# Feed-forward as one stream of chunks, weight bits ORed during attention, a tile's statistics placed elsewhere

### What does this kernel compute?

```python
def rms(x, w):
    return x * rsqrt(mean(x * x, -1) + 1e-6) * w

def attention(x):                         # 32 heads, 8 key/value heads, 64 wide
    q, k, v = rms(x @ wq.T, q_norm), rms(x @ wk.T, k_norm), x @ wv.T
    scores = q @ k.T / 8 + alibi_slope * dist      # dist = key - query, kept where -256 <= dist <= 0
    return softmax(scores) @ v  @ wo.T             # heads joined before wo

def feed_forward(x):                      # 1408 hidden, weights are -1, 0 or 1
    g, u = (x @ gate_w.T) * gate_s, (x @ up_w.T) * up_s
    return ((silu(g) * u) @ down_w.T) * down_s

x = x + layernorm(attention(layernorm(x)))
x = x + layernorm(feed_forward(layernorm(x)))
```

### What was edited?

Four things are changed.

- The test for low parts works on the raw weights: in each of the eleven attention iterations that carry a tile, three blocks of 128x512 are loaded and ORed as int32 into `used_bits` (units 19, 20 and 21). The low 16 bits are masked after attention. So the answer is there before batch 0, all four batches are in the branch, and the pass of VectorE that counted is gone.
- The feed-forward is one unrolled list of slots: 11 chunks for each batch, and two slots that transpose the next batch's z, behind chunks 7 and 8. Bank pairs go by slot. The last down product of a batch comes behind gate and up of the next batch's first chunk, and scaling, statistics and normalisation of a finished batch behind the next batch's chunks 0, 1 and 2. z has its statistics behind chunk 4 and its normalisation behind chunk 5.
- In the last batch all 11 chunks of gate and up run first (the hidden values are kept in place of used gate weights), then the down product token tile by token tile, each finished and stored by itself.
- In attention, a tile's output projection begins two units later (`START` 2 to 4), and its statistics and normalisation move from the end of the iteration and unit 2 to units 3 and 5 of the next.

```diff
-START = 2
+START = 4
+STATS_AT, NORM_AT = 3, 5
+BITS_AT = (19, 20, 21)
+Z_AT = (7, 8)
+def feed_forward_slots():
+    slots = []
+    for m in range(B):
+        for c in range(IC):
+            slots.append(("chunk", m, c))
+            if m < B - 1 and c in Z_AT:
+                slots.append(("z", m + 1, Z_AT.index(c)))
+    return slots
...
@@ sync
+            def load_bits(t):
+                at_least(sp, bits_ready, PARTS * t)
+                hold(sp)
+                for part, w in enumerate((gateT, upT, downT)):
+                    flat = w.rearrange("(p a) n -> p (a n)", p=P).rearrange("p (k c) -> k p c", c=D)
+                    sp.dma_start(f_bits[:, part], flat[bass.ds(t, 1)].rearrange("a p c -> p (a c)")).then_inc(bits_loaded, DMA)
...
                     load_residual(t)
+                    load_bits(t)
...
+            sp.wait_ge(z_normed, TT)
+            load_z(z_in, 1, z_loaded)
             for j in range(3, len(PIECES)):
                 load_piece(j)
+            for m in range(1, B):
+                sp.wait_ge(z_normed, TT * m + TT)
+                load_z(z_in, m - 1, res_loaded)
+                store_out(m - 1)
+                load_z(z_in, min(m + 1, B - 1), z_loaded if m + 1 < B else res_loaded)
...
@@ vector
+            def gather_bits(t, part):
+                dve.wait_ge(bits_loaded, DMA * PARTS * (t + 1))
+                at_least(dve, bits_ready, PARTS * t + part)
+                hold(dve)
+                new, used = (a.bitcast(mybir.dt.int32) for a in (f_bits[:, part], used_bits[:]))
...
+                    nc.vector.tensor_tensor(used, used, new, ALU.bitwise_or).then_inc(bits_ready, 1)
...
-                    if u == START and tile is not None and not (isinstance(tile, int) and tile == 0):
-                        norm_y(tile - 1, bank[7])
-                if tile is not None:
-                    stats_y(tile, bank[7])
+                    if tile is not None and not (isinstance(tile, int) and tile == 0):
+                        if u == STATS_AT:
+                            stats_y(tile - 1, bank[7])
+                        if u == NORM_AT:
+                            norm_y(tile - 1, bank[7])
+                    if tile is not None and u in BITS_AT:
+                        gather_bits(tile, BITS_AT.index(u))
...
-                nc.vector.tensor_tensor(lo, src, hi.bitcast(F32), ALU.subtract).then_inc(lo_ready, 1)
-                dve.wait_ge(lo_ready, j + 1)
-                nc.vector.tensor_scalar(src, lo.bitcast(F32), 0.0, 0.0, ALU.not_equal, ALU.add,
-                                        accum_out=lo_counts[:, j:j + 1]).then_inc(f_ready, 1)
+                nc.vector.tensor_tensor(lo, src, hi.bitcast(F32), ALU.subtract).then_inc(f_ready, 1)
...
+                if m and c == 0:
+                    dve.wait_ge(down_done, IC * m)
+                    for i in range(TT):
+                        scale_y(m - 1, i)
+                if m and c == 1:
+                    layer_stats(m - 1, ys_ready, TT * m, [y_s[:, i] for i in range(TT)], f_stats, f_moments, f_var)
+                if m and c == 2:
+                    for i in range(TT):
+                        layer_norm(m - 1, y_s[:, i], y_s[:, i], i, f_rstd, f_normed)
+                if m < B - 1 and c == 4:
+                    stats_z(m + 1)
+                if m < B - 1 and c == 5:
+                    norm_z(m + 1)
...
@@ tensor
+            def feed_forward(exact):
+                for slot, (kind, m, c) in enumerate(SLOTS):
+                    at = 2 * (slot % 2)
+                    banks_read(slot)
+                    if kind == "z":
+                        transpose_z(m, (at, at + 1), (2 * c, 2 * c + 1))
+                        continue
+                    gate_and_up(m, c, at, exact)
+                    if c and m < B - 1:
+                        down(m, c - 1, exact)
+                    if m and c == 0:
+                        down(m - 1, IC - 1, exact)
+                for i in range(TT):
+                    pe.wait_ge(ys_ready, TT * (B - 2) + i + 1)
+                    for c in range(IC):
+                        if i == 0:
+                            pe.wait_ge(h_ready, IC * (B - 1) + c + 1)
+                        mm = down_tile(B - 1, c, i, exact)
+                    mm.then_inc(down_done, 1)
+            with pe.If(lo_used == 0):
+                feed_forward(exact=True)
+            with pe.Else():
+                feed_forward(exact=False)
```

More of the change, by code:

```diff
@@ L69 @@
 CONSTANTS = 6
+LOW_BITS = 0xFFFF
+PARTS = 3
+BITS_AT = (19, 20, 21)
 def projection_schedule():
@@ L302, in piece, with hidden @@
             return (src, *(gu[at // PIECE][:, part, :, g] for part in range(2)))
+        def hidden(m, c):
+            if m < B - 1:
+                return [h[:, (IC * m + c) % 2].rearrange("p (i t) -> p i t", i=TT) for h in (h_hi, h_lo)]
+            cols = slice(P * (c % PIECE), P * (c % PIECE) + P)
+            return [gu[c // PIECE][:, part, :, 0, cols] for part in range(2)]
         block = ctx.enter_context(nc.Block())
@@ L584, in attend @@
                     finish_o(n - 1, q - 1, 1, i)
+                    if i == TT // 2 and tile is not None and not (isinstance(tile, int) and tile == 0):
+                        inverse_root(1, y_var, tile, y_rstd)
                 make_bias(n, q, 1)
@@ L624, in _, with add_z @@
                 add_residual(t)
[L628 to L633, removed]
+            def add_z(m, i):
+                pool.wait_ge(f_normed, TT * m + i + 1)
+                nc.gpsimd.tensor_tensor(out=y_s[:, i], in0=y_s[:, i], in1=z_in[:, i], op=ALU.add).then_inc(f_sum, 1)
+            for m in range(B - 1):
+                inverse_root(TT, z_var, m + 2, z_rstd)
                 inverse_root(TT, f_var, m + 1, f_rstd)
@@ L636, in feed_forward @@
                 for i in range(TT):
[L637 to L642, removed]
+                    add_z(m, i)
+            pool.wait_ge(res_loaded, DMA * B)
+            for i in range(TT):
+                inverse_root(1, f_var, B + i, f_rstd)
+                if i < TT - 1:
+                    add_z(B - 1, i)
         @block.scalar
@@ L783, in finish_tile, with round_zT @@
                     round_oT(t, m, TAIL_BANKS)
-            def round_zT(m):
-                for kc in range(KC):
+            def round_zT(m, banks, chunks):
+                for kc, at in zip(chunks, banks):
                     act.wait_ge(zT_psum, KC * m + kc + 1)
-                    nc.scalar.activation(zT_hi[:, kc], bank[kc][:], ACT.Copy).then_inc(zT_hi_ready, 1)
+                    nc.scalar.activation(zT_hi[m % 2][:, kc], bank[at][:], ACT.Copy).then_inc(zT_hi_ready, 1)
             def round_piece(j):
@@ L797, in _ @@
                 if k == 0:
-                    round_zT(0)
+                    round_zT(0, range(KC), range(KC))
                 if k in (1, 2):
@@ L805, in _ @@
             act.wait_ge(scales_loaded, 3 * DMA)
[L807 to L826, removed]
+            for slot, (kind, m, c) in enumerate(SLOTS):
+                at = 2 * (slot % 2)
+                if kind == "z":
+                    if c == 0:
+                        at_least(act, gu_psum, 2 * IC * (m - 1))
+                    round_zT(m, (at, at + 1), (2 * c, 2 * c + 1))
+                    continue
+                C = IC * m + c
+                act.wait_ge(gu_psum, 2 * C + 1)
+                at_least(act, h_ready, C)
+                nc.scalar.activation(hid[:], bank[at][:], ACT.Silu, scale=gate_sc[:, c:c + 1]).then_inc(silu_ready, 1)
+                act.wait_ge(hid_ready, C + 1)
+                if m < B - 1:
+                    at_least(act, down_done, C - 1)
+                nc.scalar.activation(hidden(m, c)[0], hid[:].rearrange("p (i t) -> p i t", i=TT), ACT.Copy).then_inc(h_hi_ready, 1)
+                if m == 0 and c + 3 < len(PIECES):
+                    if c == 0:
+                        act.wait_ge(z_stored, DMA * B * TT)
+                    round_piece(c + 3)
         @block.vector
@@ L1006, in norm_z, with split_zT @@
             def norm_z(m):
+                at_least(dve, out_stored, DMA * (m - 1))
                 for i in range(TT):
-                    layer_norm(m, z_in[:, i], z_in[:, i], i, z_rstd, z_normed)
-            def split_zT(m):
-                for kc in range(KC):
+                    layer_norm(m, y_s[:, i], z_in[:, i], i, z_rstd, z_normed)
+            def split_zT(m, banks, chunks):
+                for kc, at in zip(chunks, banks):
                     dve.wait_ge(zT_hi_ready, KC * m + kc + 1)
-                    nc.vector.tensor_tensor(zT_lo[:, kc], bank[kc][:], zT_hi[:, kc].bitcast(F32), ALU.subtract).then_inc(zT_ready, 1)
+                    nc.vector.tensor_tensor(zT_lo[m % 2][:, kc], bank[at][:], zT_hi[m % 2][:, kc].bitcast(F32), ALU.subtract).then_inc(zT_ready, 1)
             def split_piece(j):
@@ L1038, in finish_tile @@
                 stats_y(t, acc)
+            count_bits()
             for k in range(LAG):
```

(127 more changed lines are left out.)

60 lines of the change are left out of this document (34 added, 26 removed).

### Where does the old version spend its time?

One profiled execution on the slowest core, in us unless ns is written; L12 is line 12 of the kernel. 1 busy time (PEld: TensorE's weight loads), 2 busy tenths in 40 slices (PEclk: granted clock), 3 DMA queues, 4 the chain that ended last, 5 costly groups with the idle time before them and its releaser, 6 DMA issues.

```text
span 1373.2 us, 30808 instructions
## 1 busy us (share of the span) xinstructions
PE 1246.4 (91%) x9148; PEld 1049.4 (76%) x9148; DVE 956.3 (70%) x2514; ACT 768.3 (56%) x2013; POOL 362.4 (26%) x443
## 2 busy tenths in 40 slices
PE   5999999985899989999999999999799998989894
PEld 4778787864777778888888888888677786868683
DVE  4587777758899978888888888888544655362623
ACT  3555454635799977877777877778222321222221
POOL 1000000010377763443444434434211001020201
PEclk9999999996799999999999999999899999999997
DMA  4226262556455553544544444433433322020100
GB/s 154 96 98 228 108 258 97 216 202 238 155 179 178 174 192 119 172 125 137 171 127 151 137 131 164 152 125 120 146 113 112 107 92 93 1 84 9 47 15 32
DMA packets 94445, 180.38 MB, mean 131 GB/s; under 512 B 7456, under 2 KB 36256, under 8 KB 94368
## 3 DMA queue, kind: packets, MB, share of 16 engines
q1 hardware_dynamic: 94368, 179.42, 38.1%
HBM read 107.83 MB, written 71.57 MB: 131 GB/s over the span
## 4 chain that ended last, share of the span: by engine, by line
PE 56%; issue 24%; DVE 10%; DMA 4%; ACT 3%; POOL 2%; DVEq 1%; SPq 0%; POOLq 0%; ACTq 0%
PE bank L1133 17%; PE bank L1201 13%; PE bank L1155 7%; PE bank L1164 7%; PE bank L1263 4%; PE bank L1190 2%; DVE pT_lo L951 2%; DVE u_sb L944 2%; PE bank L1180 2%; PE bank L1182 2%; PE bank L1181 2%; DVE inv_rms L898 1%; DMA wo_stage<-woT 1%; DMA o_in<-o_scr 1%; ACT p_sb L747 1%
## 5 line engine op out<-in xcount | busy, mean ns | idle before, releaser
L747 ACT ACTIVATE p_sb<-u_sb,low 128x384 f32<-128x384 f32 (+2 forms) x512 | 274.2, 535 | 82.1 <-DVE low L944 54.9
L944 DVE CUSTOM_DVE_ANT_0 u_sb<-bank,bias 128x384 f32<-128x384 f32 (+2 forms) x512 | 231.8, 453 | 64.5 <-PE bank L1155 45.2
L1164 PE MATMUL bank<-ident,p_sb 128*128 128x128 f32 x1152 | 224.5, 286 | 43.4 <-DVE pT_lo L951 39.2
L1155 PE MATMUL bank<-k_st,q_st 128*128 128x384 f32 (+2 forms) x1024 | 253.9, 330 | 5.6 <-DVE v_out L918 2.9
L951 DVE TENSOR_TENSOR pT_lo<-bank,pT_hi 128x384 f16<-128x384 f32 (+2 forms) x512 | 232.0, 453 | 26.9 <-ACT pT_hi L755 16.4
L755 ACT ACTIVATE pT_hi<-bank 128x384 f16<-128x384 f32 (+2 forms) x512 | 205.1, 401 | 51.9 <-PE bank L1164 48.0
L1164 PEld LDWEIGHTS bank<-ident,p_sb 128*128 128x128 f32 x1152 | 140.8, 143 | 83.4 <-ACT p_sb L747 33.0
L1155 PEld LDWEIGHTS bank<-k_st,q_st 128*128 128x128 f32 x1024 | 179.7, 196 | 29.4 <-DVE low L944 3.5
L1263 PE MATMUL bank<-zT_hi,gu 128*128 128x512 f32 x440 | 161.5, 399 | 2.5 <-issue 1.3
L1180 PE MATMUL bank<-v_st,pT_hi 128*128 128x64 f16 x1152 | 157.8, 195 | 0.5 <-DVE pT_lo L951 0.5
L1182 PE MATMUL bank<-v_st,pT_lo 128*128 128x64 f16 x1152 | 157.6, 195 | 0.0
(11 more groups left out here) (109 smaller groups left out, 2469.5 us busy)
## 6 DMA issues: line engine op xcount, KB each, us to landing
q_scr<-qk SPq DMA_DIRECT2D x64, 512.0 KB, 2.7
q_st<-q_scr SPq DMA_DIRECT2D x32, 1024.0 KB, 7.7
k_st<-k_scr SPq DMA_DIRECT2D x64, 256.0 KB, 3.0
o_scr<-o_out SPq DMA_DIRECT2D x128, 128.0 KB, 2.5
o_in<-o_scr SPq DMA_DIRECT2D x16, 1024.0 KB, 5.3
k_scr<-qk SPq DMA_DIRECT2D x16, 512.0 KB, 2.6
x_in<-x SPq DMA_DIRECT2D x4, 1024.0 KB, 8.4
w_stage<-wqT SPq DMA_DIRECT2D x4, 1024.0 KB, 6.3
```

Source lines behind the costliest of these rows:

```text
L747: nc.scalar.activation(p_sb[:, u % RING, 0:w], u_sb[:, u % RING, 0:w], ACT.Exp, scale=-1.0, bias=low[:, u % RING:u % RING + 1], accum_out= ...
L944: nc.vector.tensor_tensor_reduce(out=u_sb[:, u % RING, 0:w], in0=bank[u % 2][:, 0:w], in1=bias[:, 2 * u // UNITS, u % REP, at:at + w], sca ...
L1155: mm = nc.tensor.matmul(bank[u % 2][:, 0:w], q_st[:, s, r, P * i:P * i + P], k_st[:, s, part, P * key:P * key + w], start=(part == 0), sto ...
L1164: mm = nc.tensor.transpose(bank[2 + u % 2][:, P * j:P * j + P], p_sb[:, u % RING, P * j:P * j + P], ident[:])
```

### What were the times without the change?

| | us |
|---|---|
| time, median of 3 (lowest to highest) | 1378.05 (1374.04 to 1379.8) |
| the profiled execution's time | 1375.0 |
| its span in the profile | 1373.2 |
| PE busy (matmul) | 1246.4 (91%) |
| DVE (VectorE) busy | 956.3 (70%) |
| ACT (ScalarE) busy | 768.3 (56%) |
| POOL (GpSimd) busy | 362.4 (26%) |
| granted TensorE clock, mean | 0.964 of full speed |

### Did it help?

Faster: a run takes 5.1% less time than it did.

The changed kernel takes 1306.46 us (median of 4, 1303.32 to 1309.66) where the kernel before takes 1378.17 us: a ratio of 0.9493, 95% interval 0.9469 to 0.9517. Its profiled execution took 1309.66 us, the longest of the four, so the two profiles differ by less than the medians: 1373.2 - 1307.9 = 65.3 us of span.

A forecast was written before the change was run, and what follows sets the result against it. TensorE was taken to bound the kernel where the change acts, held up only at batch borders; 30.5 + 21 + 8.5 - 9 - 7 = 44 us off 1378 gave 1334 us, range 1319 to 1351.

The forecast's parts named there:

- batch 0 without the third product: Feed-forward, batch 0: leaving out 132 matmuls of 0.231 us each gives 30.5 us, all on the path.
- borders: Feed-forward, between batches: moving the last-chunk wait and VectorE's finished-batch work among chunks gives about 7 us at three borders, 21 us.
- the end: After TensorE's last matmul: one token tile left instead of four, 17.5 us becoming an estimated 9 us, a gain of 8.5.
- new waits in the feed-forward: Batch 0's first chunks wait longer for weight piece 3, and VectorE's extra work lengthens some chunks: 9 us lost together.
- attention: Attention iterations: 33 ORs take 23 us of VectorE, a third reaching the path, 7 us lost; moved statistics change little.

### Why was the prediction right in direction and wrong in size?

The prediction was 1334 us, 44 us faster, as 30.5 (batch 0 without the third product) + 21 (borders) + 8.5 (the end) - 9 (new waits in the feed-forward) - 7 (attention). The kernel takes 1306.46 us, 71.7 less than before, and is outside the range of 1319 to 1351.

The main cause of the gain is the feed-forward, 48.6 of the 65.3 us between the profiles, and it has two nearly equal parts. With batch 0's third product put back alone the kernel took 1330.05 us, 23.6 more. With the three batch borders put back alone it took 1327.31 us, 20.9 more.

**The step that failed is the one on attention.** The prediction had TensorE held up only at the batch borders, and so put the ORs of the raw weights down at 7 us on the path and said that a tile's moved statistics change little. But in ten iterations of attention TensorE of the kernel before waited 22.8 us for `pT_lo` (the rest of the transposed probabilities, made by VectorE), and after the change 9.5 us for `pT_lo` and for ScalarE's `p_sb`. Attention and the projections behind it became 7.7 us shorter in the profiles where 7 us longer was forecast, so this term alone is 14.7 us off. The stretch is 506.8 us in the changed kernel, and 507.6 and 506.6 us in the two runs that changed only the feed-forward (the third product and the borders put back). Both halves of the step were wrong.

- The ORs. VectorE's idle time in attention was taken as one pool, of which a third would be missing. Without the loads and the ORs the kernel took 1304.22 us, 2.2 less; ten iterations took 408.9 us and not 411.5. With the ORs in wide units (those over three key tiles, units 26 to 28 in place of 19 to 21) the kernel took 1304.39 us and the ten iterations 408.9 us as well. In the changed kernel the ORs stand in the half of an iteration where TensorE had no idle time before (21.31 of 21.31 us), and VectorE's 2.05 us an iteration cost 0.25 us there. In wide units they stand in the other half, but ahead of the waits at the border of two iterations, and cost nothing. So they go under TensorE's work in both places; why the first still costs 0.25 us is open.
- The moved projection, statistics and normalisation. With all three at their old places the kernel took 1318.84 us, 12.4 more; ten iterations took 418.1 us for 411.5, and TensorE's waits for `pT_lo` in them were 22.4 us again. So these moves are the gain in attention. At the border of two iterations TensorE was idle for 2.38 of 20.31 us, and the rows of this wait could be seen before the change: in each of the ten iterations three waits for `pT_lo`, the longest 1.26 us in the iteration shown, for a `pT_lo` that stood in VectorE's queue behind the statistics. ScalarE's `pT_hi`, which it needs too, was ready no sooner than the statistics were done (both 753.97 us), so the statistics alone are not shown to be the cause of that wait. The Trainium skill says of VectorE, in "TensorE: Matmul & The Clock Gate", section "Architectural detail: the array is 16× 32×32, not 1× 128×128", that its queue is strict FIFO (first in, first out); the trace of the changed kernel agrees, as a `pT_lo` whose `pT_hi` was done at 756.36 us starts at 757.22, behind var_eps at 757.15. With the projection's start alone put back the kernel took 1325.26 us, 18.8 more, as TensorE then waited 0.55 us for the normalised tile y_n in front of its projection, in each of ten iterations, and 17.2 us for `pT_lo`. Statistics at the iteration's end with the later projection were not tried, so how the gain divides between the moves is open.

**The borders.** Forecast 21 us, measured 20.9 with the borders alone put back: right, and by the mechanism named (the wait for the last chunk, VectorE's work on the finished batch, and the lower clock). With them back TensorE waits 24.2 us for h_lo and hid (the hidden values' rest, and the hidden values), 15.7 us of it at the three borders, where the changed kernel has 8.4 us in all and 0.9 us outside batch 0's one long wait. The clock over the feed-forward is 0.96 for 0.99.

**Batch 0.** Forecast 30.5 us for its 132 matmuls, measured 23.6 with them put back. The difference had been forecast too, as a part of the 9 us of new waits: z of batch 1 is loaded ahead of weight piece 3, and TensorE waits 7.5 us for the first chunks. With the longer chunks this wait is 2.0 us. The other part of the 9 us, chunks made longer by VectorE's extra work, did not come: all other waits of the feed-forward are 0.9 us together. And 48.6 - 24.7 - 20.7 = 3.2 us of the feed-forward's gain are in neither experiment. The counting pass, 16.0 us of VectorE's time in batch 0 before, is gone too: TensorE waited 1.2 us for it, once. The rest is open, and the pass was not tried alone.

**The end.** Forecast 8.5 us, measured 17.5 - 6.3 = 11.2 in the profiles: right in mechanism, and 2.7 us too small, since I estimated 9 us for one token tile and it takes 6.3.

**What is left.** The terms by the profiles, 48.6 + 11.2 + 7.7 - 2.2 = 65.3 us, are 21 us more than forecast: 14.7 from attention, 6.1 from the feed-forward, 2.7 from the end, less the 2.2 us in code that the change leaves alone. The further 6.4 us up to the medians' 71.7 are the place of the profiled executions in their spreads: the one after is the longest of its four, the one before 3.2 us under its median. The 2.2 us are no effect of the change: among the changed kernel and the six runs, which have the same code there, the time up to the second bias product of the first iteration that carries a tile lies between 529.6 and 534.8 us.

### What carries over to other kernels?

Cut a stage that repeats into its parts before pricing an instruction on a second engine. The mean of the stage told neither price here: where the bounding engine does not wait, 2.05 us of extra VectorE work an iteration cost 0.25 us in one place and nothing in another, and the place where it waits gave time back when a short chain was moved away from it together with the work that depends on it. A border between batches costs the wait, the work on the finished batch and the clock behind it; run the end of one batch inside the start of the next, and split only the very last one by tiles, so that one tile's work stands behind the last matmul. Removing work from a stage that also loads its operands gives back less than its own time, here 23.6 of 30.5 us.

### What did the runs show of the hardware?

The clock fell on short waits as well. With the projection's start put back, no wait of TensorE at the border was longer than 0.79 us, with three of 0.55 to 0.79 us within 2.6 us, and the next 24 us ran at 0.93 in the mean, at the beginning at the lower of the two levels (1.2 of 2.4 GHz), with 0.43 us from the start of a 512-wide matmul to the next start for 0.23. TensorE had been busy for 1.90 of the 4 us from 720 to 724; the clock was 0.59 from 724 to 726, 0.56 from 726 to 728, and 1.00 from 728 on. Short waits do not always do it: in the kernel before, waits of 1.29, 0.27 and 0.82 us within 5.4 us (713.36 to 718.69) left it at 1.00. In the feed-forward after the change the clock was at the lower level behind one wait of 7.54 us:

```profile
1062.14 0.79 PE L1340 MATMUL bank<-dn,h_hi 128*128 128x512 f32 x1 [7.54 <-DVE h_lo L1129]
1062.73 0.63 PE L1340 MATMUL bank<-dn,h_lo 128*128 128x512 f32 x1
1063.16 0.63 PE L1340 MATMUL bank<-dn,h_hi 128*128 128x512 f32 x1
```

The Trainium skill, "TensorE: Matmul & The Clock Gate", section "What's actually happening", says that a gate passes a part of the clock's pulses according to how busy the engine has been recently; both traces agree.

VectorE's normalisation of 128x512 took about twice the time where GpSimd adds beside it. In the groups of the changed kernel's feed-forward the same operation on the same shape stands with two means, 1029 ns for the finished batch, whose tiles GpSimd adds up meanwhile, and 540 ns for z, where GpSimd is idle. The 12 of the finished batches last from 541 to 1525 ns each. In the last batch, where each tile is normalised before GpSimd adds it, the same operation on y_s takes 546 to 548 ns, so the tile is not the reason. That GpSimd's add is the reason was not tried alone.

```profile
L893 DVE TENSOR_SCALAR y_s<-y_s,moments,rstd 128x512 f32<-128x512 f32 x12 | 11.6, 1029 | 0.0
...
L893 DVE TENSOR_SCALAR y_s<-z_in,moments,rstd 128x512 f32<-128x512 f32 x12 | 5.7, 540 | 0.0
```
